# Causal attention: whole q and k parts in SBUF, stored and gathered group by group of heads

## What was changed

The parts are kept whole, `[128, 2, 3, 2048]` bf16, in place of a ring of four slots, so nothing waits for a slot; the ring of rests lies in `PT`, which is written later. No store is issued until all parts are made. Then each group of heads is stored (six transfers, of 8 partitions for each head, rows of 2048 tokens), waited for and gathered: two groups (heads 0 and 1) at once, the other four one behind each of the first four heads' rows. In GpSimd's program the power of the normalisation stands ahead of the masks, and the add of the projection's bias stands behind the first split of maxima.

```diff
--- before.py
+++ after.py
@@ -1512,7 +1512,7 @@
 SLOTS_ST = 3
 PRING = 6
 GROUPS = ((0, 1), (1, 2), (2, 4), (4, 8), (8, 12), (12, 16))
-EARLY = 3
+EARLY = 2
 
 
 def pieces_of(u):
@@ -1596,8 +1596,7 @@
         future = k.sb("c_future", [P, 2, P], BF16, ctx=ctx)
         sel = k.sb("c_sel", [P, DH, HEADS, DH], ctx=ctx)
         xnT = k.sb("xnT_c", [P, TOKENS], ctx=ctx)
-        rest = k.sb("qk_rest", [P, RING, BANK], ctx=ctx)
-        parts = k.sb("qk_parts", [P, RING, PARTS, BANK], BF16, ctx=ctx)
+        parts = k.sb("qk_parts", [P, 2, PARTS, TOKENS], BF16, ctx=ctx)
         blockmax = k.sb("blockmax", [P, 2, BATCH, len(BLOCKS)], ctx=ctx)
         runmax = k.sb("runmax", [P, 2, BATCH, len(BLOCKS)], ctx=ctx)
         fresh = k.sb("c_fresh", [P, BATCH, len(BLOCKS)], ctx=ctx)
@@ -1614,11 +1613,12 @@
         rec = k.sb("c_rec", [P, 2 * P], ctx=ctx)
         bank = k.ps("c_bank", [P, 8, BANK], ctx=ctx)
         ln = Norm(k, tag, ctx)
+        rest = PT[:, 0:RING // BATCH].rearrange("p r b n -> p (r b) n")
         O, tm = bank[:, 6, :], bank[:, 7, :].bitcast(BF16)
         (s_w, s_ldve, s_t, s_xT, s_qk, s_hi, s_rest, s_mid, s_lo, s_v, s_vcopy, s_set, s_fill, s_bias, s_ones, s_fresh) = (
             k.sem(n) for n in ("s_cw", "s_cldve", "s_ct", "s_cxT", "s_qk", "s_hi", "s_rest", "s_mid", "s_lo", "s_v",
                                "s_vcopy", "s_cset", "s_cfill", "s_cbias", "s_cones", "s_cfresh"))
-        s_out = [k.sem(f"s_parts{r}") for r in range(RING)]
+        s_out = [k.sem(f"s_parts{g}") for g in range(len(GROUPS))]
         s_gat = [k.sem(f"s_gather{g}") for g in range(len(GROUPS))]
         (s_mx, s_nm, s_neg, s_split, s_ms, s_tm, s_tme, s_row, s_st, s_pt, s_mk, s_av, s_ot, s_den, s_rec, s_bc, s_yn,
          s_y) = (
@@ -1630,6 +1630,10 @@
         def slot_of(x):
 
             return bank[:, 2 * ring[x][0]:2 * ring[x][0] + 2, :]
+
+        def part(n, s):
+
+            return parts[:, n % 2, s, n // 2 * BANK:(n // 2 + 1) * BANK]
 
         def free_slot(eng, x):
 
@@ -1647,23 +1651,25 @@
                 sp.dma_start(wide[:, 1, :], w["bproj"].rearrange("(a n) -> a n", a=1).to_broadcast([P, D])).then_inc(s_w, 16)
                 sp.dma_start(wp[:, :], w["wproj"]).then_inc(s_w, 16)
 
-                for n in range(NQK):
-                    c, m = n // 2, n % 2
-                    sp.wait_ge(s_lo, n + 1)
-                    for s0, part, count in COPIES[m]:
-                        src = parts[:, n % RING, part:part + count, :] if count else parts[:, n % RING, part:part + 1, :].to_broadcast([P, 2, BANK])
-                        sp.dma_start(parts_dram[m, :, :, s0:s0 + (count or 2), c * BANK:(c + 1) * BANK].rearrange("h d s t -> (h d) s t"),
-                                     src).then_inc(s_out[n % RING], 16)
-                    if n == 0:
-                        sp.wait_ge(s_ones, 1)
-                        for b in range(BATCH):
-                            o = HALFP * b + MAXROW
-                            sp.dma_start(KA[o:o + PARTS, :, :], ones[:, :].unsqueeze(1).to_broadcast([PARTS, HEADS, SEQ])).then_inc(s_fill, 16)
-                for r in range(RING):
-                    sp.wait_ge(s_out[r], 16 * len(COPIES[r % 2]) * NQK // RING)
+                sp.wait_ge(s_ones, 1)
+                for b in range(BATCH):
+                    o = HALFP * b + MAXROW
+                    sp.dma_start(KA[o:o + PARTS, :, :], ones[:, :].unsqueeze(1).to_broadcast([PARTS, HEADS, SEQ])).then_inc(s_fill, 16)
+                sp.wait_ge(s_lo, NQK)
+
+                def store(g):
+                    h0, h1 = GROUPS[g]
+                    at = slice(h0 * DH, h1 * DH)
+                    for m in range(2):
+                        for s0, part, count in COPIES[m]:
+                            src = (parts[at, m, part:part + count, :] if count
+                                   else parts[at, m, part:part + 1, :].to_broadcast([(h1 - h0) * DH, 2, TOKENS]))
+                            sp.dma_start(parts_dram[m, h0:h1, :, s0:s0 + (count or 2), :].rearrange("h d s t -> (h d) s t"),
+                                         src).then_inc(s_out[g], 16)
 
                 def gather(g):
                     h0, h1 = GROUPS[g]
+                    sp.wait_ge(s_out[g], 16 * sum(map(len, COPIES)))
                     for b in range(BATCH):
                         o, at = HALFP * b, slice(b * SEQ, (b + 1) * SEQ)
                         for m, dst in enumerate((QA, KA)):
@@ -1671,6 +1677,7 @@
                                          ).then_inc(s_gat[g], 16)
 
                 for g in range(EARLY):
+                    store(g)
                     gather(g)
 
                 def send_rows(h):
@@ -1694,6 +1701,7 @@
                     while rows < rows_due(u):
                         send_rows(rows)
                         if EARLY + rows < len(GROUPS):
+                            store(EARLY + rows)
                             gather(EARLY + rows)
                         rows += 1
                     while outs < outs_due(u):
@@ -1716,6 +1724,8 @@
                 nc.gpsimd.tensor_copy(sel[:, :, :, :], k.ident[:, :].rearrange("p (h s) -> p s h", s=DH).unsqueeze(3).to_broadcast(
                     [P, DH, HEADS, DH])).then_inc(s_set, 1)
                 pool.wait_ge(s_set, 5)
+                pool.wait_ge(ln.s_var, 1)
+                nc.gpsimd.tensor_tensor(ln.rstd[:, :], ln.var[:, :], ln.halfpow[:, :], ALU.pow).then_inc(ln.s_rstd, 1)
                 for n, base in enumerate((0, HALFP, -HALFP)):
                     nc.gpsimd.affine_select(out=shifted[:, n, :], in_=zb[:, :], compare_op=ALU.not_equal, fill=1.0, base=base,
                                             pattern=[[-1, P]], channel_multiplier=1).then_inc(s_set, 1)
@@ -1727,13 +1737,12 @@
                         at = slice(HALFP * half, HALFP * (half + 1))
                         nc.gpsimd.tensor_copy(t[at, s, :], shifted[at, 3 * n + shift, :]).then_inc(s_set, 1)
                 pool.wait_ge(s_set, 19)
-                pool.wait_ge(ln.s_var, 1)
-                nc.gpsimd.tensor_tensor(ln.rstd[:, :], ln.var[:, :], ln.halfpow[:, :], ALU.pow).then_inc(ln.s_rstd, 1)
-                pool.wait_ge(ln.s_rstd, 1)
-                pool.wait_ge(s_w, 6 * 16)
-                pool.wait_ge(ln.s_xn, TILES)
-                nc.gpsimd.tensor_tensor(k.x[:, :, :], k.x[:, :, :], wide[:, 1, :].unsqueeze(1).to_broadcast([P, TILES, D]),
-                                        ALU.add).then_inc(s_bias, 1)
+
+                def add_bias():
+                    pool.wait_ge(s_w, 6 * 16)
+                    pool.wait_ge(ln.s_xn, TILES)
+                    nc.gpsimd.tensor_tensor(k.x[:, :, :], k.x[:, :, :], wide[:, 1, :].unsqueeze(1).to_broadcast([P, TILES, D]),
+                                            ALU.add).then_inc(s_bias, 1)
 
                 def split(h):
                     pool.wait_ge(s_neg, h + 1)
@@ -1768,6 +1777,8 @@
                     while rows < (HEADS if u >= ENDED else maxima_due(u) // NMX):
                         split(rows)
                         rows += 1
+                        if rows == 1:
+                            add_bias()
                     if u >= 0:
                         causal(u)
 
@@ -1778,8 +1789,7 @@
 
                 def low(n):
                     dve.wait_ge(s_mid, n + 1)
-                    nc.vector.tensor_tensor(parts[:, n % RING, 2, :], rest[:, n % RING, :], parts[:, n % RING, 1, :],
-                                            ALU.subtract).then_inc(s_lo, 1)
+                    nc.vector.tensor_tensor(part(n, 2), rest[:, n % RING, :], part(n, 1), ALU.subtract).then_inc(s_lo, 1)
 
                 for n in range(NQK):
                     m = n % 2
@@ -1787,7 +1797,7 @@
                     if n >= RING:
                         dve.wait_ge(s_lo, n - RING + 1)
                     nc.vector.scalar_tensor_tensor(rest[:, n % RING, :], bank[:, 4 + n % RING, :], bias[:, m:m + 1],
-                                                   parts[:, n % RING, 0, :], ALU.add, ALU.subtract).then_inc(s_rest, 1)
+                                                   part(n, 0), ALU.add, ALU.subtract).then_inc(s_rest, 1)
                     if n >= 1:
                         low(n - 1)
                 low(NQK - 1)
@@ -1836,7 +1846,7 @@
 
                 def middle(n):
                     act.wait_ge(s_rest, n + 1)
-                    nc.scalar.copy(parts[:, n % RING, 1, :], rest[:, n % RING, :]).then_inc(s_mid, 1)
+                    nc.scalar.copy(part(n, 1), rest[:, n % RING, :]).then_inc(s_mid, 1)
 
                 act.wait_ge(s_w, 6 * 16)
                 columns(0)
@@ -1845,8 +1855,7 @@
                     if m == 0 and n // 2 + 1 < NB:
                         columns(n // 2 + 1)
                     act.wait_ge(s_qk, n + 1)
-                    wait(act, s_out[r], 16 * len(COPIES[m]) * (n // RING))
```

(2 more changed lines are left out.)

## The program it belongs to

```python
# T = 2 x 1024 tokens of 128 channels, 16 heads of 8 channels
x = x + 0.5 * ffn0(layernorm(x))             # FP4 quantised FFN
x = x + delta_attention(layernorm(x))
x = x + 0.5 * ffn0(layernorm(x))
x = x + 0.5 * moe1(layernorm(x))
x = x + causal_attention(layernorm(x))       # the stage that the change touches
x = x + 0.5 * moe1(layernorm(x))

def causal_attention(x, Wqkv, bqkv, Wproj, bproj):
    q, k, v = split(x @ Wqkv + bqkv, 3)      # each (2, 16 heads, 1024, 8)
    att = einsum('bhqd,bhkd->bhqk', q, k) / sqrt(8)
    att = softmax(where(tril, att, -inf))
    y = einsum('bhqk,bhkd->bhqd', att, v)    # back to (2, 1024, 128)
    return y @ Wproj + bproj
```

## Baseline

| | us |
|---|---|
| median of 3 runs | 1197.16 (1190.34 to 1198.5) |
| the profiled execution's own time | 1195.82 |
| its span | 1194.1 |
| busy: TensorE, VectorE, GpSimd, ScalarE | 752.4, 720.6, 393.6, 340.8 |
| TensorE idle before the first maxima of the stage | 24.3 |
| ScalarE idle until stores freed its slot (5 times in the parts) | 13.0 |
| first variance written in the stage | 758.1 |
| mean granted TensorE clock | 0.833 of full |

### One profiled run, no edit

The page is one execution under the profiler, slowest core; times in us unless marked ns, Lnnn a source line. Parts: engine busy times, 40 slices in busy tenths (PEclk is TensorE's granted clock), DMA queues, the critical chain, the costliest instruction groups (busy, mean ns, idle before and its releaser), DMA issues. The chain is left out here.

```text
span 1194.1 us, 15342 instructions
## 1 busy us (share of the span) xinstructions
PE 752.4 (63%) x5421; PEld 505.7 (42%) x5421; DVE 720.6 (60%) x1277; ACT 340.8 (29%) x579; POOL 393.6 (33%) x574
## 2 busy tenths in 40 slices
PE   0076443876766896845664678317788878735694
PEld 0044321266665894633453345113333333234362
DVE  3676547569998777348744323628888887244232
ACT  0021126100000550001211134222666666701142
POOL 1234210046665952014331525401322232212343
PEclk9987656679999897866865889666999999975997
DMA  3200000000000000000003121274700000000203
GB/s 107 55 0 1 1 10 0 0 1 1 1 1 1 1 2 0 1 0 1 0 1 119 37 68 41 72 224 77 113 8 8 7 8 9 7 2 12 79 30 95
DMA packets 42833, 35.89 MB, mean 30 GB/s; under 512 B 6119, under 2 KB 37288, under 8 KB 42760
## 3 DMA queue, kind: packets, MB, share of 16 engines
q1 hardware_dynamic: 40200, 29.61, 10.3%
q0 software_dynamic: 2560, 5.31, 1.4%
HBM read 17.45 MB, written 15.89 MB: 28 GB/s over the span
## 5 line engine op out<-in xcount | busy, mean ns | idle before, releaser
L1808 DVE TENSOR_REDUCE blockmax<-c_bank 128x8 f32<-128x1024 f32 x144 | 174.9, 1223 | 47.4 <-PE c_bank L1934 41.1
L1871 ACT ACTIVATE PT<-c_bank 128x1024 f32<-128x1024 f32 x144 | 145.4, 1025 | 71.4 <-PE c_bank L1956 71.4
L764 PE MATMUL sums<-prod,ident 128*128 128x128 f32 x512 | 67.9, 293 | 33.3 <-DVE prod L790 33.3
L1970 PE MATMUL c_bank<-PT,V 128*9 128x256 f32 (+3 forms) x960 | 78.6, 431 | 14.5 <-POOL PT L1762 10.4
L1927 PE MATMUL c_bank<-KA,QA 48*128 48x128 bf16 (+3 forms) x608 | 59.9, 282 | 44.1 <-DMA KA<-qk_parts_dram 24.3
L764 PEld LDWEIGHTS sums<-prod,ident 128*128 128x128 f32 x512 | 63.9, 204 | 37.2 <-DVE prod L790 36.4
L1762 POOL TENSOR_SCALAR_AFFINE_SELECT PT<-PT 128x256 f32<-128x256 f32 x128 | 49.0, 406 | 85.3 <-ACT PT L1871 85.3
L1441 POOL DMA_INDIRECT routed_results<-results_m,rows_m x48 | 45.8, 955 | 79.9 <-DVE results_m L1418 78.4
L1956 PE MATMUL c_bank<-QA,KA 51*128 51x128 bf16 (+3 forms) x480 | 56.9, 302 | 16.7 <-DMA QA<-nrows 16.1
L1424 DVE TENSOR_TENSOR r_h_m<-r_silu_m,r_gu_m 128x256 f32<-128x256 f32 x48 | 20.2, 421 | 70.3 <-ACT r_silu_m L1409 70.3
L727 POOL TENSOR_TENSOR decayed<-decayed,outer 128x512 f32<-128x512 f32 x32 | 40.5, 1266 | 50.8 <-DVE outer L809 50.8
(11 more groups left out here) (318 smaller groups left out, 1791.9 us busy)
## 6 DMA issues: line engine op xcount, KB each, us to landing
sorted_rows<-blank SPq DMA_DIRECT2D x2, 1584.0 KB, 10.6
rows_m<-sorted_rows SPq DMA_DIRECT2D x12, 264.0 KB, 4.7
qk_parts_dram<-qk_parts SPq DMA_DIRECT2D x8, 384.0 KB, 3.3
QA<-qk_parts_dram SPq DMA_DIRECT2D x6, 384.0 KB, 7.7
KA<-qk_parts_dram SPq DMA_DIRECT2D x6, 384.0 KB, 9.4
back_m<-routed_results SPq DMA_DIRECT2D x8, 256.0 KB, 3.7
qk_parts_dram<-qk_parts SPq DMA_DIRECT2D x8, 256.0 KB, 3.1
m_gu<-in_rt_gate SPq DMA_DIRECT2D x1, 1024.0 KB, 6.1
```

The lines of the kernel that those rows point to most:

```text
L764: ins = nc.tensor.matmul(sums[:, kind, 0], k.ident[:, :], prod[:, kind, e // HALF, :, e % HALF, :], start=(e == 0), stop=(e == DH - 1))
L1808: nc.vector.tensor_reduce(blockmax[:, h % 2, :, HALFQ * n:HALFQ * (n + 1)], slot_of((1, m)).rearrange("p b (n c) -> p b n c", c=P), AX.X, ...
L1871: nc.scalar.activation(PT[:, u % PRING, :, :], slot_of((0, u)), ACT.Exp, scale=SCALE).then_inc(s_pt, 1)
L1970: ins = nc.tensor.matmul(O[32 * g:32 * g + DH + 1, f * P:f * P + n], V[:, b, j, h, :], PT[:, u % PRING, b, o:o + n], start=(j == 0), stop= ...
```

## Measured

The kernel now needs 1.1% more time.

| | before | after |
|---|---|---|
| median, us | 1194.21 (11 runs, 1187.78 to 1198.5) | 1206.99 (11 runs, 1200.11 to 1212.38) |
| ratio | | 1.011, 95% interval 1.0079 to 1.0141 |
| profiled execution, its span | 1195.82, 1194.1 | 1214.64, 1212.9 |
| first maxima | 804.88 | 791.36 |
| rows of head 0 sent | 819.89 | 806.43 |

The change made the kernel 12.8 us slower; by the interval, between 9.4 and 16.8. In the traces the start was won, 13.5 us; by the rows of head 5 it had been lost and 16.5 us more. The profiled execution lies 7.6 us above the median of its kernel and above all of its eleven runs; 2.6 us of that trace's difference arise after 1044 us, in the last head, and are not followed here. So the 16.5 us of the traces are a little more than the 12.8 of the medians, and inside their interval.

What follows compares the result with a forecast made beforehand. It took TensorE's 24.3 us idle before head 0's gather, then a period of about 14 us per head, as the bound. 1197 - 17 + 4.5 + 10 gave about 1194, set at 1192 for hidden stalls; range 1179 to 1206 us.

Steps and rivals of the forecast that it cites:

- the mechanism that decided: Head of causal attention: every later group is stored, waited for and gathered on the queue sending rows; stalls 4.5 and 10 us.
- The start: Head of causal attention: last parts at about 776.6, not 794.4; first maxima near 788, 17 us sooner.
- The first stall: Heads 2 and 3, needed about 10 us after the first rows are sent; queue work of 14.5 us, stall 4.5 us.
- stores 6: SyncE's queue behind head 0's rows: 6 us for stores, beside rows 1.5 and gather 7, giving 14.5 us.
- The later stalls: Rows of heads 2, 3 and 4 behind gathers and outputs: some 3 to 4 us each, 10 in all.
- The hope that a part of the stalls would be hidden: Stalls of the attention stage: a part may be hidden, moving the likeliest case from about 1194 to 1192 us.
- The named way to the other side: Few-partition stores at half rate, late rows 7 us each, start gains only 13: 1210 us; slower by over 1% given 0.15.

## Afterwards

### Why the prediction was wrong: the stalls behind the stores were sized at half

The main cause of the 12.8 us: the stores of heads 2 to 15, which had stood ahead of all maxima, now stand between each head's rows and the gather behind them, on SyncE's one queue and in the stretch of scores. In the traces they add four stalls of 8.9, 10.6, 3.9 and 6.6 us, 30.0 in all, against 13.5 us won at the start; the difference, 16.5, lies within the interval of the measured 12.8 (9.4 to 16.8). With these stores left out, the gathers of the same size reading head 0's stored rows, and everything else as changed, no stall is left, and the kernel took 1176.98 us, 30 less than the 1206.99 of the change and 1.4% less than the kernel before.

Point by point:

- The forecast was 1192 us, in a range of 1179 to 1206; 1206.99 lies outside, and the time moved the other way. The prediction named the mechanism that decided and put its price at half: 14.5 us of stalls where the traces show 30.0. It also started from 1197 us, the median of three runs; over eleven it is 1194.21.
- The start: right in kind. Parts whole in SBUF and the earlier power bring the last parts from 794.4 to 778.6, where 776.6 was forecast. Six stores and a gather then take 12.8 us where 11.4 was allowed, and the first maxima start at 791.36, 13.5 us sooner and not 17.
- The first stall, heads 2 and 3 behind head 0's rows: forecast 4.5 us, measured 8.9. That these heads are needed about 10 us after the rows are sent was read rightly: TensorE began to wait 9.9 us after. The failing term is "stores 6": from the first of the six to the gather's first it took 9.4 us (807.98 to 817.41), and the same six had been put at 7.2 for the start (4.2 to issue, 3 to land). Six issues take 5.9 us, not 4.2: each store took about 0.97 us to issue where the stores of before took 0.7 in the median; and they land 4.3 to 4.8 us after issue, not 3. TensorE waited 7.7 us for the gather, and the copies of rows fell back by 8.9.
- The later stalls: forecast 10 us for three heads, measured 21.1. This is the term that decided. Store and gather were put at 19 us against a period of 14. The two figures named for it, 1.5 MB at 341 GB/s and 9.4 us to landing, give only 14 (an estimate, 4.6 and 9.4), yet 19 is close to what happened: 9.1 us from first store to first gather, and about 10 from there until the last gather landed (an estimate from the issues and the median of 8.9). Set against the period, that is 5 us for each row; the sum charged 3 to 4 without a reason. TensorE's waits for the rows of heads 2, 3 and 4 were 8.0, 2.3 and 4.6 us longer than undisturbed, 5.0 in the mean.
- Rows that are sent on time land late while large transfers run, and that is 9.9 of these 14.9 us. Those of head 2 left at 847.85 and the scores started at 854.20, 6.35 us later, where 2.8 is the undisturbed figure; those of head 3 left 0.02 us after their copy and took 5.1 us. The order in one queue isn't needed for that: in the kernel before with the rows moved to ScalarE's queue, rows and gather started in the same instant and the scores waited 11.9 us.
- The other 5.0 us are rows that leave the queue late, 4.5 of them for head 2. SyncE's program is itself too long, which the sum never added up: a round of rows, six stores, their wait, four gathers and eight outputs takes 18.3 us, and the rows of head 2, copied by 843.4, left at 847.85. With heads 2 to 15 in groups of two this way stood alone. Each gather had half the bytes and no row landed late, but there were seven such rounds, the rows left every 18.3 to 19.2 us, and the kernel took 1216.85 us.
- The wait for the stores is the small part: with the gathers issued right behind the stores, reading head 0's stored rows, the stalls still came to 24 us, and the kernel took 1204.72.
- A third piece was not in the sum at all. The three waits for rows make 14.9 us, and the stage was set back by 21.1; 6.2 us come on top. Behind each of them TensorE runs for some us at half its clock, which the section on the hardware shows: 8.9 us of idle before head 2's scores, 8.0 more than the 0.84 of the undisturbed trace, set the stage back by 10.6. That the whole of the 6.2 is the clock is not shown by a run.
- The hope that a part of the stalls would be hidden, by which the forecast was lowered from 1194 to 1192, was idle: with the stores of heads 2 to 15 left out the kernel was 30 us faster, as much as the stalls add up to.
- The named way to the other side, at 1210 us, came nearest: it assumed each late row to cost 7 us, and they cost 7.0 in the mean (21.1 in three), of which 5.0 is the wait and the rest comes after it. Its reason, stores from 8 to 32 partitions at half the rate, is borne out as a rate: with the DMA engines fully busy the stores of the kernel before ran at 340 GB/s, those of two heads at 124 and those of four at 219, as the section on the hardware shows. That this rate is what made the rows late is not shown: stores of one head, with the DMA engines little over half busy (a share of 0.56 from 779 to 784), took 8.9 us to the first gather, those of two heads 9.4 and those of four 9.1 to 9.3, so six issues and a landing take that long whatever the bytes.

That it is the place of the stores, in time and in the queue together, and not their presence is shown by doing them all ahead, from ScalarE's queue while that engine had nothing to do: no stall is left, 11.3 us are paid at the start for running beside the first stores and gathers, and the kernel takes 1190.71 us, ratio 0.9957 (0.9919 to 0.9995).

### What to carry to other kernels

When transfers move onto a queue that also carries a small, urgent one, add up that queue's whole round in issue time and waits, all users of it included, and set it against the period of the loop: here 18.3 us against 13.9. Then ask whether the large transfers of one round have landed when the next small one is sent; here they had not, and that cost more than the queue (9.9 us against 5.0). A small transfer on the path is to be sent ahead of the large ones and with none of them in flight; a queue of its own didn't protect it here. And price a stall with the restart, not with the idle time alone: 21.1 us for 14.9 of waits.

### What the runs showed of the hardware

The clock after a stall. Windows of the kernel after (stretch, its length, busy time of each engine with its number of instructions, granted clock of TensorE, DMA share, GB/s): the stall before head 2's scores, and what follows.

```profile
845.00:854.00 9.00, 0.32 (x6) 0.04 (x2) 1.29 (x2) 1.02 (x1) 0.90 (x3) 0.77 1.05 187
854.00:860.00 6.00, 5.80 (x52) 2.41 (x54) 2.45 (x2) 2.05 (x2) 0.41 (x1) 0.50 0.71 151
860.00:868.00 8.00, 5.96 (x83) 2.62 (x81) 6.14 (x6) 5.67 (x8) 2.28 (x9) 1.00 1.05 165
```

Behind 8.9 us of idle, TensorE runs at 0.50, so 1.2 GHz, and is busy for 5.80 of 6 us; then the clock is back at 1.00, 2.4 GHz. Behind the other waits, of 7.7, 3.1 and 5.5 us, the granted clock was 0.50 from 824 to 829, from 874 to 877 and from 893 to 897, with TensorE busy throughout, and 1.00 after that (from 830, 879 and 899); the kernel before has 1.00 from 845 to 873. The same work in the kernel before, at full clock, and in the kernel after, behind the stall:

```profile
851.39 1.05 PE L1970 MATMUL c_bank<-PT,V 128*9 128x256 f32 x16
```

```profile
855.38 1.89 PE L1979 MATMUL c_bank<-PT,V 128*9 128x256 f32 x16
```

16 products with V took 1.05 us there and 1.89 here.

Stores from few partitions. Windows of the kernel after while it stores the parts of two heads (16 partitions) and of four (32), with no gather in flight:

```profile
808.50:813.00 4.50, 3.72 (x34) 1.79 (x34) 2.53 (x3) 2.62 (x3) 0.92 (x2) 0.50 1.17 124
...
831.50:836.00 4.50, 3.73 (x60) 1.96 (x60) 3.72 (x4) 3.32 (x4) 1.17 (x3) 1.00 1.06 219
```

The DMA engines are fully busy (shares of 1.17 and 1.06, as the profile counts them), and move 124 and 219 GB/s. The stores of the kernel before, from 128 partitions and in rows of 512 tokens, moved 340 GB/s at a share of 1.03 (792 to 797 us). Number of partitions and length of rows changed together, so which of them does it is open.

Two engines that issue at once. In the kernel with the stores ahead, ScalarE's 24 stores took 32.3 us, 1.34 each, beside SyncE's; where SyncE alone issued, one took 0.95. And while they ran, six stores of SyncE that had taken 5.7 us took 9.8 (784.24 to 794.02). In those 9.8 us the two engines together issued about 13 stores (an estimate from ScalarE's mean), one in 0.74 us, so two issuing engines aren't twice the issue rate.
